# A convolution block in 8x8 Fourier patches: the last strip with pair-summed products and its own order, small inputs and the last aggregate moved, inverse transforms directly behind forward ones

### Which function is being tuned?

```python
x: (2, 384, 256, 256) f32
def conv(x, fft_filter, w_in, w_dw, w_out):          # P = 8
    t = einsum('bchw,oc->bohw', x, w_in)
    tp = t.reshape(b, hid, h // P, P, w // P, P)
    tf = rfft2(tp, axes=(3, 5)) * fft_filter[None, :, None, :, None, :]
    t = irfft2(tf, s=(P, P), axes=(3, 5)).reshape(b, hid, h, w)
    t = conv_general_dilated(t, w_dw, 'SAME', groups=hid)          # 3x3, depthwise
    x1, x2 = t[:, :hid // 2], t[:, hid // 2:]
    return einsum('bchw,oc->bohw', gelu(x1) * x2, w_out)
out = x + conv(group_norm(x), ...)    # one mean and variance per image and group of 12 channels
```

### What was edited?

Five things are changed.

- The eleven small inputs are issued one by one behind chunks 6 to 16 of the image, and the splitting of the output weights on DVE comes before chunk 24.
- The statistics of the last channel tile are aggregated in two steps: 29 of 32 chunks, turned into one entry by six small operations, and then that entry with the last three chunks.
- An inverse transform stands between the forward transform of a slot and its mixing, one slot later than before (the right column two slots later), on PE and in ACT's order of copies.
- Windows 8 and 9 have products on ACT, summed by DMA: both pairs in window 8, one pair in window 9.
- The last iterations have another order on PE (`SUMMED_AFTER`, `OUT_SLOTS`), POOL, ACT and DVE.

```diff
+SMALL_FROM = RING
+SPLITS_AT = 24
...
+MERGED = NCHUNK - 3
...
 TENSOR_WINDOWS = (NW - 3, NW - 2)
-SUMMED_AFTER = {(NW - 3, 1): NW - 3, (NW - 3, PARTS - 1): NW - 2}
...
-PRODUCT_LATER = {0: 1, **{w: 0 for w in range(1, NW - 3)}, NW - 3: 5}
+SUMMED_AFTER = {(NW - 3, 0): NW - 3, (NW - 3, PARTS - 1): NW - 2}
...
+PRODUCT_LATER = {0: 1, **{w: 0 for w in range(1, NW - 3)}}
 OUT_SLOTS = {1: (5, 6, 7, 8, 9, 10, 11, 12, 12, 13, 13, 14),
-             NW - 3: (3, 4, 8, 8, 13, 13, 13, 13, 18, 18, 18, 18),
+             NW - 3: (8, 8, 8, 8, 13, 13, 13, 13, 18, 18, 18, 18),
...
     for i, name in enumerate(inverses):
-        slots[1 if few or S == 0 else min(i, 2)].append(name)
+        slots[1 if few or S == 0 else i + 1].append(name)
...
         for n in range(len(pairs)):
-            work += PAIR_COLUMNS
+            work += PAIR_COLUMNS + sum(COLUMNS[job[0]] for job in bank_jobs(S, v)[n] if job[0] != "y")
...
                 until = work
-            work += sum(COLUMNS[job[0]] for job in bank_jobs(S, v)[n])
+            work += sum(COLUMNS[job[0]] for job in bank_jobs(S, v)[n] if job[0] == "y")
...
 DMA_TAPS = {2: ((0, 1), (0, -1)), 0: ((0, 1), (0, -1))}
-DMA_WINDOWS = range(2, NW - 3)
+DMA_WINDOWS = {2: range(2, NW - 1), 0: range(2, NW - 2)}
...
-    return DMA_TAPS.get(tile, ()) if w in DMA_WINDOWS else ()
...
-def dma_before(w):
...
-    return sum(v < w for v in DMA_WINDOWS)
+    return DMA_TAPS[tile] if tile in DMA_TAPS and w in DMA_WINDOWS[tile] else ()
...
+def dma_before(tile, w):
...
+    return sum(v < w for v in DMA_WINDOWS[tile])
...
-    return 4 * dma_before(w) + list(DMA_TAPS).index(tile) * 2 + i + 1
+    first = 2 * sum(dma_before(k, w) for k in DMA_TAPS)
+    return first + (2 if tile == 0 else 0) + i + 1
...
-    return 2 if 2 <= w < NW - 3 else 0
+    return 2 if 2 <= w < NW - 1 else 0
...
-                return tmp[:, m // 2, SR // 2 * (m % 2):SR // 2 * (m % 2 + 1)]
+                return t_buf[:, (win_strip(w) + 1) % 2, m, 4:4 + SR // 2, 1:1 + SIDE]
...
         def _(sp):
-            for dst, src in ((wi[:], w_in.rearrange("(k p) o -> p k o", p=P)),
...
-                sp.dma_start(dst, src).then_inc(set_in, 16)
+            small = ((wi[:], w_in.rearrange("(k p) o -> p k o", p=P)),
...
+                     (taps[:], w_dw.rearrange("(k p) o -> p k o", p=P)))
...
-                sp.wait_ge(gelu_ready, (NW - 3) * 2)
+                sp.wait_ge(g_ready, (NW - 3) * 2)
+                sp.wait_ge(tmp_ready, products_made(NW - 4, 0, 1))
+                for k in range(KT):
+                    sp.wait_ge(tap[k], taps_before(k, NW - 3))
+                    if k != vector_first(NW - 4):
+                        sp.wait_ge(center_ready[k], centers_before(k, NW - 3))
...
                                  x_all[n // NCHUNK, n % NCHUNK]).then_inc(chunk_in[n % RING], 16)
+                    if SMALL_FROM <= n < SMALL_FROM + len(small):
+                        dst, src = small[n - SMALL_FROM]
+                        sp.dma_start(dst, src).then_inc(set_in, 16)
...
                 pool.wait_ge(tap[k], taps_before(k, w + 1))
-                pool.wait_ge(pair_in[k], dma_before(w + 1) * 16)
+                pool.wait_ge(pair_in[k], dma_before(k, w + 1) * 16)
...
             for S in range(NW + 1):
-                add_pair(S, 2)
-                add_taps(S, 2)
+                if S == NW - 3:
+                    add_pair(S, 2)
+                    add_taps(S, 2)
+                    add_pair(S, 0)
+                    add_taps(S, 0)
+                    add_pair(S + 1, 2)
+                    add_x(S - 1, 0)
+                    add_x(S - 1, 1)
+                    add_taps(S + 1, 2)
+                    add_x(S - 1, 2)
+                    continue
+                if S < NW - 3:
+                    add_pair(S, 2)
+                    add_taps(S, 2)
                 add_x(S - 1, 0)
-                add_pair(S, 0)
-                add_taps(S, 0)
+                if S < NW - 3:
+                    add_pair(S, 0)
+                    add_taps(S, 0)
...
-            def through_mixing(n):
+            def through_mixing(n, inverses=()):
                 forward(n + AHEAD)
+                for job in inverses:
+                    bank_job(*job)
...
                     for i, jobs in enumerate(bank_jobs(S, p)):
+                        inverses = [job for job in jobs if job[0] != "y"] if S else []
                         if i < len(pairs):
-                            through_mixing(pairs[i])
+                            through_mixing(pairs[i], inverses)
+                            jobs = jobs[len(inverses):]
...
                 if h == 0:
+                    there = there_before(w)
...
                         wait(act, halo_ready, win_strip(w) * KT)
-                        wait(act, pair_in[0], dma_before(w) * 16)
+                        wait(act, pair_in[0], dma_before(0, there) * 16)
                     elif k == 2:
-                        wait(act, tap_in[0], dma_before(w) * 16)
+                        wait(act, tap_in[0], dma_before(0, there) * 16)
                     else:
-                        act.wait_ge((pair_in if i == 0 else tap_in)[2], dma_before(w + 1) * 16)
+                        act.wait_ge((pair_in if i == 0 else tap_in)[2], dma_before(2, w + 1) * 16)
...
+                    c0_next = halves(center, NW - 2, 0)
+                    m_next = [halves(product, NW - 2, 2, i) for i in range(2)]
                     between = (
-                        (c2, l1, [], [], [make_diag]),
-                        ([], [], h0 + h1 + h2, [], c1[:1] + g0 + g2nd + c1[1:]),
-                        MOST * ([],),
+                        (m[0], l1, [make_diag], m[1], c0),
+                        (m[2] + c1[:1] + m[3] + m_next[0] + m_next[1] + c0_next + c1[1:], [], h0 + h1 + h2, g2nd, []),
+                        ([], [], [], [], g0),
...
                     between = (
-                        (c2, l1, c2_last, c1_last, []),
-                        (g0, c1[:1] + g2nd + c1[1:], [], [], []),
-                        (l2, [], [], [], []),
-                        (halves(leading_part, w, 1), [], [], [], []),
+                        (l1, [], c1[:1], g2nd, c2_last + c1_last + g0 + c1[1:]),
+                        (l2, [], [], [], halves(leading_part, w, 1)),
+                        MOST * ([],),
+                        MOST * ([],),
...
                             task()
+                        jobs = bank_jobs(S, p)[i]
+                        early = [job for job in jobs if job[0] != "y"] if S and i < len(pairs) else []
+                        for job in early:
+                            evacuate(*job)
...
                             evacuate_rest(pairs[i] + AHEAD - 1)
-                        for job in bank_jobs(S, p)[i]:
+                        for job in jobs[len(early):]:
...
+            def split_weights():
...
+                dve.wait_ge(set_in, 176)
+                nc.vector.tensor_copy(minus_one[:], diag_s).then_inc(diag_ready, 1)
...
+            aggregated = bnst[:, (MERGED * (CHUNK // BN) - 1) * 6:]
...
                 k, c = n // NCHUNK, n % NCHUNK
+                if n == SPLITS_AT:
+                    split_weights()
...
                 ins.then_inc(chunk_used, 1)
+                if k == KT - 1 and c == MERGED - 1:
...
+                    dve.wait_ge(chunk_used, n + 1)
+                    nc.vector.bn_aggr(mv[:, k], bnst[:, 0:MERGED * (CHUNK // BN) * 6]).then_inc(merged, 1)
+                    dve.wait_ge(merged, 1)
+                    for half in range(2):
+                        nc.vector.memset(aggregated[:, 3 * half:3 * half + 1], MERGED * CHUNK / 2).then_inc(merged, 1)
+                        nc.vector.tensor_copy(aggregated[:, 3 * half + 1:3 * half + 2], mv[:, k, 0:1]).then_inc(merged, 1)
+                        nc.vector.tensor_scalar(aggregated[:, 3 * half + 2:3 * half + 3], mv[:, k, 1:2],
+                                                MERGED * CHUNK / 2, None, ALU.mult).then_inc(merged, 1)
...
                     dve.wait_ge(chunk_used, n + 1)
-                    nc.vector.bn_aggr(mv[:, k], bnst).then_inc(stat_ready, 1)
+                    if k == KT - 1:
+                        dve.wait_ge(merged, 7)
+                    nc.vector.bn_aggr(mv[:, k], aggregated if k == KT - 1 else bnst).then_inc(stat_ready, 1)
...
             link(nc.vector.tensor_tensor(v[10], v[6], v[7], ALU.mult))
+            link(nc.vector.tensor_tensor(v[11], v[9], v[10], ALU.mult))
...
-            link(nc.vector.tensor_tensor(v[11], v[9], v[10], ALU.mult))
...
                 a, b, c = todo
-                if 2 <= w < NW - 2:
-                    return c + a + b[:4], b[4:], [lambda: product(2), lambda: product(0)]
+                products = [lambda: product(2), lambda: product(0)]
+                if 2 <= w < NW - 1:
+                    return c, a, b, products
...
                 b = b[3:]
-                return ops, b, [lambda: product(2), lambda: product(0)]
```

(75 more changed lines are left out.)

### What did one profiled run look like?

The page is one execution under the profiler, slowest core; times in us unless marked ns, Lnnn a source line. Parts: engine busy times, 40 slices in busy tenths (PEclk is TensorE's granted clock), DMA queues, the critical chain, the costliest instruction groups (busy, mean ns, idle before and its releaser), DMA issues.

```text
span 946.8 us, 10242 instructions; the slowest of 8 cores (939.5 to 946.8 us)
## 1 busy us (share of the span) xinstructions
PE 614.4 (65%) x3796; PEld 568.4 (60%) x3796; DVE 795.9 (84%) x846; ACT 420.8 (44%) x723; POOL 68.2 (7%) x83
## 2 busy tenths in 40 slices
PE   0000000000010499899999999999999999998996
PEld 0000000000010499899998999999999999998555
DVE  4887897888877617787899999999999999997887
ACT  0000000000010135656777778778678679675343
POOL 0000000000000000001022011110110110210001
PEclk9999999999999999999999999999999999999898
DMA  8999999999999322137499599797798897786367
GB/s 252 343 341 345 341 344 340 340 343 340 337 342 315 123 68 68 51 69 111 111 164 190 121 217 220 200 190 206 174 268 204 203 207 204 184 189 192 89 178 208
DMA packets 61493, 206.68 MB, mean 218 GB/s; under 512 B 27828, under 2 KB 29956, under 8 KB 41732
## 3 DMA queue, kind: packets, MB, share of 16 engines
q1 hardware_dynamic: 43348, 157.46, 49.5%
q0 software_dynamic: 18096, 48.57, 28.8%
HBM read 155.68 MB, written 25.17 MB: 191 GB/s over the span
## 4 chain that ended last, share of the span: by engine, by line
PE 46%; DMA 29%; DVE 17%; issue 5%; ACT 2%; SPq 1%; POOL 0%; DVEq 0%; ACTq 0%
DMA t_buf<-in_x_all 26%; PE ps L618 8%; DVE acc L1124 7%; PE ps L681 7%; PE ps L646 6%; PE ps L647 6%; PE ps L648 6%; DVE y L1050 5%; DMA acc<-tmp 3%; PE ps L713 2%; PE ps L631 2%; PE ps L714 2%; PE ps L717 2%; PE ps L715 2%; PE ps L716 2%
## 5 line engine op out<-in xcount | busy, mean ns | idle before, releaser
L1124 DVE SCALAR_TENSOR_TENSOR acc<-t_buf,taps,acc 128x2048 f32<-128x2048 f32 (+4 forms) x224 | 387.6, 1737 | 3.6
L618 PE MATMUL ps<-dft_s,xt 128*128 128x128 f32 x870 | 124.9, 281 | 248.4 <-DMA xt<-in_x_px 247.7
L1050 DVE BATCH_NORM_STATS2 y<-t_buf 128x6 f32<-128x512 f32 x384 | 236.9, 680 | 57.6 <-DMA t_buf<-in_x_all 57.1
L618 PEld LDWEIGHTS ps<-dft_s,xt 128*128 128x128 f32 x870 | 118.8, 196 | 254.7 <-DMA xt<-in_x_px 248.8
L774 ACT ACTIVATE bx_hi<-ps 128x384 fp32r<-128x384 f32 x145 | 71.9, 496 | 274.0 <-PE ps L618 270.3
L646 PE MATMUL ps<-wi_hi,bx_hi 128*128 128x384 f32 x435 | 160.0, 368 | 3.0 <-DVE tf L1103 1.6
L648 PE MATMUL ps<-wi_hi,bx_lo 128*128 128x384 f32 x435 | 147.9, 340 | 0.0
L647 PE MATMUL ps<-wi_lo,bx_hi 128*128 128x384 f32 x435 | 147.7, 340 | 0.0
L1103 DVE TENSOR_TENSOR tf<-ps,fil 128x384 f32<-128x384 f32 x145 | 80.0, 553 | 49.9 <-PE ps L648 48.2
L681 PE MATMUL ps<-dftt_s,tf 128*128 128x128 f32 (+1 forms) x816 | 106.4, 274 | 3.8 <-DVE tf L1103 3.8
L681 PEld LDWEIGHTS ps<-dftt_s,tf 128*128 128x128 f32 x816 | 103.1, 191 | 6.5 <-DVE tf L1103 6.4
(11 more groups left out here) (73 smaller groups left out, 592.5 us busy)
## 6 DMA issues: line engine op xcount, KB each, us to landing
t_buf<-in_x_all SPq DMA_DIRECT2D x94, 1024.0 KB, 15.9
xt<-in_x_px SPq DMA_DIRECT2D x72, 384.0 KB, 5.2
y<-in_x_own POOLq DMA_DIRECT2D x18, 1024.0 KB, 13.1
out<-y SPq DMA_DIRECT2D x18, 1024.0 KB, 7.5
tmp<-tmp POOLq DMA_DIRECT2D x12, 1024.0 KB, 9.1
acc<-tmp POOLq DMA_DIRECT2D x12, 1024.0 KB, 8.9
t_buf<-in_x_all SPq DMA_DIRECT2D x8, 256.0 KB, 16.1
y<-in_x_own POOLq DMA_DIRECT2D x3, 600.0 KB, 13.6
```

Of the source, the lines that this page charges most:

```text
L618: mm = nc.tensor.matmul(dft_bank(n)[:, k * P:(k + 1) * P], xt[:, u % XRING, q, k * P:(k + 1) * P], dft_s[:], start=(k == 0), stop=(k == KT ...
L1050: ins = nc.vector.bn_stats(bnst[:, at:at + 6], ring[:, n % RING, i * BN:(i + 1) * BN])
L1124: nc.vector.scalar_tensor_tensor(dst, src, weight, dst, ALU.mult, ALU.add).then_inc(tap[k], 1)
```

### How fast was the old version?

| | us |
|---|---|
| median of 3 runs | 948.31 (948.15 to 949.29) |
| the profiled execution | 948.57, its span 946.8 |

### What was predicted before the run?

It took image loads to bound the first 318 us, PE and DVE nearly full from 400 to 850 us, and their mutual waits the last 90 us; 3 + 1 + 5 + 7 = 16 us gave 932 us, range 925 to 943.

### What happened to the run time?

The kernel needs nearly the same time, 0.44% more.

The changed kernel took 953.05 us in the median, the kernel before 949.29 us beside it: a ratio of 1.0044, interval 1.0032 to 1.0057. It is slower by about 4 us; 932 us was forecast.

A forecast was written before the change was run, and what follows sets the result against it.

The forecast's parts named there:

- the tail: Windows 8 to 10: output product moved from before the last mixing, six half-strip taps leaving DVE; 7 us of about 12 counted.
- The rival: ScalarE behind DMA sums, output banks full, PE stopping twice some 10 us; later right edge stalls DVE: 953 us, slower 0.05.
- The start: Image loading and statistics: 3 us from issuing small inputs later, 1 us net from aggregating the last statistics in two steps.
- The middle: Six strips: inverses behind forwards remove about eight operation changes per strip and PE's small waits; 5 us counted.

### Why was the prediction wrong?

**The main cause: ScalarE's queue behind the DMA sums of the last strip.** The forecast gave the tail (windows 8 to 10) a gain of 7 us, out of some 12, for the taps that leave DVE and for the early output product that no longer holds PE and DVE. The tail lost 5.4 us: from 1.2 us ahead at the last strip's last `rest` to 4.2 us behind at the end. In the changed kernel ScalarE makes the first channel tile's products into the buffers in which the last tile's products are still being summed and added by DMA. It waited 6.06 and 6.42 us for that. The copy that frees a bank of PE's stood behind the wait, and PE stopped for 3.47 us. With the products in buffers of their own, and every DMA sum kept, the kernel took 0.9978 of the time before instead of 1.0044: the wait cost 6.3 us, more than the whole loss. Taking the DMA sums away, with some 8 us more work on DVE, gave 1.0012. So the number of DVE's taps was not what bound the changed kernel's tail: from 858 us on DVE was busy for 61.7 us, where it was 69.0 before (the slowest cores), and yet it ended only 1.4 us earlier. DVE's order of work has a part in the wait, though: in the chain of waits five taps of the last tile stand ahead of the DMA addition (867.05 to 873.54 us), which itself took 4.57 us. With the wait gone the moved taps were worth 3.2 us (0.9978 against 1.0012), against the 7 us forecast for the tail.

The Trainium skill says in "TensorE: Matmul & The Clock Gate", section "Architectural detail: the array is 16× 32×32, not 1× 128×128", that ScalarE and VectorE take their work strictly first in, first out. The trace agrees: ScalarE's copy of a tap sum that PE had finished came at 884.24 us, right behind the delayed products.

**The rival was named, and was not weighed.** The prediction described ScalarE behind the DMA sums and filled output banks as the strongest way to end slower, at 953 us, and gave slower 0.05. The kernel took 953.05 us. The step that failed is the 7 us: the wait was booked as a discount on a gain. It should have been placed in ScalarE's order of work, where the copies of PE's banks follow it. That the rival's time fits so closely is luck: PE's two stops in the tail took 3.47 and 3.32 us and not some 10, and only the first lay behind the DMA sums. The other half of the rival, a stall of DVE at each strip by the later right edge, did not come: DVE waited 40.2 us for PE's mixing from 330 to 858 us, and 40.0 us before.

**A second wait in the same queue.** ScalarE's rounding of window 9 was placed ahead of five of window 8's six copies and waited 3.87 us for DVE; PE stopped for 3.32 us. Between the start of the second tap sum and window 8's last store the changed kernel lost 3.2 us to the kernel before. With the rounding two parts later the ratio fell from 1.0044 to 1.0027, about 1.6 us, with intervals that overlap. With the DMA sums gone the same move took it from 1.0012 to 0.995, some 6 us, which is clear: each of the two waits hides part of the other. The later rounding together with buffers of their own for the products was not tried.

**Late copies of window 8 put off the end, as far as the traces show it.** Window 8's last store waits for the DMA that adds x, and the stores of windows 9 and 10 are queued behind it. It left 3.5 us later than before (939.24 against 935.71 us), while DVE ended 1.4 us earlier (939.41 against 940.80 us). From that store to the end it took 9.5 us in the changed kernel, and as long in each of the four runs whose window 9 was stored from the same buffer, in the median of the cores; in the kernel before it took 8.6 us. That the queue's order itself holds the end is read from the traces: a run with the stores in another order was not made.

**The 15 us by which the first tap sum came earlier were not a gain.** In the slowest core's trace before, 11.0 us of work (inverse transforms and four output products) stood between that sum and the mixing, or inside the mixing; it only moved behind the sum. Of the other 3.9 us, 3.47 went into PE's wait. The first three outputs behind it took 2.3, 2.1 and 1.6 us instead of the 1.17 us of later ones, but the lower clock was no new loss: in the kernel before the two outputs ahead of the sum took 2.3 and 2.1 us as well.

**The start: 4 us forecast, 2.2 measured.** The small inputs were priced as a loss of 4.8 us of transfer, of which 3 were to come back. They are 1.34 MB, which is 3.9 us at 342 GB/s, and these still move; 0.9 us is what was there to win, and the last chunk landed 0.8 us earlier. The aggregate in two steps was sized well: from the last landing to the last aggregate it took 3.05 us instead of 4.38, a gain of 1.3 us against 1 us forecast.

**The middle: 5 us forecast, 0.6 lost.** The longer first product behind a transform (0.48 us instead of 0.40) was taken for a cost that goes away with the change of operation. An inverse right behind a forward transform only moved it: the forward transform takes 0.67 us instead of 0.59 up to what follows it, and the slot 4.49 us as before. PE's waits for DVE and for ScalarE's copies ahead of inverses and outputs (3.8 and 2.6 us on the slowest core) did go, but PE now waits 7.8 us at six places for ScalarE to copy the low part of a transformed pair out of its bank; at the one that the chain of waits shows, ScalarE stood behind a DMA sum of 11.51 us. With the tail as before, start and middle together gave 1.0003 (0.998 to 1.0027).

**Not the main cause: the stores' rows.** The change stores window 9's sums from rows of 512 bytes. With rows of 4 KB in their place the ratio was 1.0053 (1.0034 to 1.0071), no better than 1.0044. The Trainium skill gives 512 bytes in "DMA: Bandwidth & Descriptors", section "Specifications", as the smallest transfer at line rate. The ratio agrees, in that longer rows brought no gain; the traces do not quite, since the three stores of 512 KB landed in 5.7 us from rows of 512 bytes and in 5.1 us from rows of 4 KB, and the stretch from window 8's last store to the end fell from 9.5 to 8.4 us. That store left 0.8 us later in the same run, so what the rows cost by themselves stays open; by these numbers it is about 1 us at most.

### What carries over to other kernels?

When work moves from a busy engine to one that has time, write down what stands behind it in that engine's queue: ScalarE was 45% busy, and a wait in front of a copy that frees a bank cost the kernel 6.3 us, where the moved work was worth 3.2 us once the wait was gone. A wait for a buffer can be taken away with another buffer: here a stretch that was free by then turned a loss of 0.4% into a gain of 0.2%. At the end of a kernel look for the first store in the queue that cannot go yet, and not only for the engine that ends last.

### What did the runs show of the hardware?

- After PE's wait of 3.47 us the granted clock was 0.54 in the mean of the next 9 us, near the lower of the two levels (1.2 of 2.4 GHz), and output matmuls took 0.63 us instead of 0.40. In the kernel before, the clock was 0.57 from 868 to 872 us, behind a wait of 2.85 us, and 0.68 from 872 to 880.3 us. With the products in buffers of their own PE had no such wait, but its clock fell to 0.83 in the mean from 880 to 890 us all the same, where it had just run transforms 16 and 2 columns wide. None of these runs shows by itself which of the two brings the clock down.
- A DMA sum within the core's buffers took, in the median from issue to landing, 6.5 us for 512 KB of a pair and 4.7 us into `acc`, and 8.7 and 9.2 us for 1,024 KB. Other traffic ran beside it.
